# G ahead of the LoRA and gate matmuls, V behind them, in a gated linear attention layer

### Which function is being tuned?

```python
q, k = heads(h @ Wq), heads(h @ Wk)                 # 4 heads of 256
v    = heads(h @ Wv)                                # 4 heads of 512
gk   = log_sigmoid(h @ Wgk1 @ Wgk2 + bgk2) / 16
o    = gla_chunked(q, k, v, gk)                     # S = diag(exp(b_last)) S + k_state^T v ; o = q_g S + intra
g    = h @ Wg
o    = rms(o) * g_norm_w * silu(g)
x    = layernorm(x + o @ Wo)
W    = fake_quant(W)                                # 8 bits, per tensor, both FFN weights
x    = layernorm(x + ffn(x))                        # 1024 -> 4096 -> 1024, each with a LoRA of rank 16, gelu
```

### What was edited?

In each step TensorE does G (into R[1]) where V was, and V (into R[0]) where G was; the waits for weights and banks go with them. ScalarE takes the silu of G first and V's copy directly behind it; both halves of the gate's exponentials and the gate's input now stand ahead of the silu. The Q/K projection and VectorE's program are unchanged.

```diff
@@ TensorE
                     if qk_last:
-                        e.wait_ge(s["ve_q"], 4 * nq - 1)
+                        e.wait_ge(s["ve_q"], 4 * nq)
                     else:
-                        e.wait_ge(s["ac_v"], g)
+                        e.wait_ge(s["ac_g"], g)
                     if t == 0 and c == 0:
-                        e.wait_ge(s["wv%d" % h], 16)
+                        e.wait_ge(s["wg_%d" % h], 16)
                     for k in range(8):
-                        mm = e.matmul(out=R[0][:], lhsT=x0[:, k * 512 + c * 128:k * 512 + (c + 1) * 128],
-                                      rhs=wv[:, h * 4096 + k * 512:h * 4096 + (k + 1) * 512],
+                        mm = e.matmul(out=R[1][:], lhsT=x0[:, k * 512 + c * 128:k * 512 + (c + 1) * 128],
+                                      rhs=wg[:, h * 4096 + k * 512:h * 4096 + (k + 1) * 512],
                                       start=(k == 0), stop=(k == 7))
-                    mm.then_inc(s["pe_v"], 1)
+                    mm.then_inc(s["pe_g"], 1)
...
                     if qk_last:
-                        e.wait_ge(s["ve_q"], 4 * nq)
+                        e.wait_ge(s["ve_q"], 4 * nq - 1)
                     else:
-                        e.wait_ge(s["ac_g"], g)
+                        e.wait_ge(s["ac_v"], g)
...
-                    mm.then_inc(s["pe_g"], 1)
+                    mm.then_inc(s["pe_v"], 1)
@@ ScalarE
                     gate_out(GK_AT[u], (0,))
-                if g < NS:
-                    e.wait_ge(s["pe_v"], g + 1)
...
-                    e.activation(out=vt[g % 3], in_=R[0][:], func=AF.Copy, bias=0.0).then_inc(s["ac_v"], 1)
                 if u in GK_AT:
                     gate_out(GK_AT[u], (1,) if u in QK_AT else (0, 1))
...
                     e.activation(out=gs[g % 4], in_=R[1][:], func=AF.Silu).then_inc(s["ac_g"], 1)
+                if g < NS:
+                    e.wait_ge(s["pe_v"], g + 1)
...
+                    e.activation(out=vt[g % 3], in_=R[0][:], func=AF.Copy, bias=0.0).then_inc(s["ac_v"], 1)
```

More of the change, by code:

```diff
@@ L636, in _ @@
                     if qk_last:
-                        e.wait_ge(s["ve_q"], 4 * nq)
+                        e.wait_ge(s["ve_q"], 4 * nq - 1)
                     else:
-                        e.wait_ge(s["ac_g"], g)
+                        e.wait_ge(s["ac_v"], g)
                     if t == 0 and c == 0:
-                        e.wait_ge(s["wg_%d" % h], 16)
+                        e.wait_ge(s["wv%d" % h], 16)
                     for k in range(8):
-                        mm = e.matmul(out=R[1][:], lhsT=x0[:, k * 512 + c * 128:k * 512 + (c + 1) * 128],
-                                      rhs=wg[:, h * 4096 + k * 512:h * 4096 + (k + 1) * 512],
+                        mm = e.matmul(out=R[0][:], lhsT=x0[:, k * 512 + c * 128:k * 512 + (c + 1) * 128],
+                                      rhs=wv[:, h * 4096 + k * 512:h * 4096 + (k + 1) * 512],
                                       start=(k == 0), stop=(k == 7))
-                    mm.then_inc(s["pe_g"], 1)
+                    mm.then_inc(s["pe_v"], 1)
                     e.wait_ge(s["ve_q"], 16 * t + 4 * h + 4)
@@ L844, in _ @@
                     e.activation(out=gs[g % 4], in_=R[1][:], func=AF.Silu).then_inc(s["ac_g"], 1)
+                if g < NS:
+                    e.wait_ge(s["pe_v"], g + 1)
+                    if g >= 3 and ends(g - 3):
+                        e.wait_ge(s["pe_o"], g - 2)
+                    elif g >= 3:
+                        e.wait_ge(s["pe_kv"], 2 * nst(g - 3))
+                    e.activation(out=vt[g % 3], in_=R[0][:], func=AF.Copy, bias=0.0).then_inc(s["ac_v"], 1)
                 if u >= 0:
```

### What does the profiler show before the change?

One profiled execution on the slowest core, in us unless ns is written; L12 is line 12 of the kernel. 1 busy time (PEld: TensorE's weight loads), 2 busy tenths in 40 slices (PEclk: granted clock), 3 DMA queues, 4 the chain that ended last, 5 costly groups with the idle time before them and its releaser, 6 DMA issues.

```text
span 2033.1 us, 31507 instructions; the slowest of 8 cores (2027.3 to 2033.1 us)
## 1 busy us (share of the span) xinstructions
PE 1987.2 (98%) x9552; PEld 896.2 (44%) x9552; DVE 869.8 (43%) x1411; ACT 771.8 (38%) x1267; POOL 528.0 (26%) x723
## 2 busy tenths in 40 slices
PE   5999999999999999999999999999999999999998
PEld 2444444444444444444444444444444444444443
DVE  2567777777777777655102212320321223113202
ACT  3567655666666766640412104003022031040130
POOL 3322233222232223224700050330500501404200
PEclk9999999999999999999999999999999999999999
DMA  9947563657545454578447065173380570651631
GB/s 157 177 145 184 162 177 110 168 168 194 170 148 143 128 134 130 165 188 197 129 125 186 1 166 145 39 177 96 87 195 29 137 174 11 166 135 52 177 103 63
DMA packets 193840, 276.46 MB, mean 136 GB/s; under 512 B 111392, under 2 KB 136224, under 8 KB 191200
## 3 DMA queue, kind: packets, MB, share of 16 engines
q1 hardware_dynamic: 189776, 253.04, 45.1%
q0 software_dynamic: 3904, 21.40, 6.5%
HBM read 215.83 MB, written 54.53 MB: 133 GB/s over the span
## 4 chain that ended last, share of the span: by engine, by line
PE 92%; DMA 3%; DVE 2%; ACT 2%; issue 1%; DVEq 0%; POOL 0%; SPq 0%; ACTq 0%; POOLq 0%
PE r L778 22%; PE r L723 11%; PE r L550 10%; PE r L643 10%; PE r L621 9%; PE o L746 7%; PE r L746 7%; PE pt L746 3%; PE psc L746 3%; PE r L693 2%; PE o L673 2%; DMA mem<-WfcT 1%; PE o L678 1%; DMA wts<-Wk 1%; PE o L760 1%
## 5 line engine op out<-in xcount | busy, mean ns | idle before, releaser
L887 ACT ACTIVATE mem<-r,cols 128x512 bf16<-128x512 f32 x256 | 198.9, 777 | 798.3 <-PE r L778 798.3
L778 PE MATMUL r<-mem,wts 128*128 128x512 bf16 x2048 | 443.5, 379 | 0.6 <-ACT mem L887 0.6
L778 PEld LDWEIGHTS r<-mem,wts 128*128 128x128 bf16 x2048 | 200.3, 98 | 242.4 <-issue 1.0
L485 POOL TENSOR_SCALAR lnc<-lnc 128x1 f32<-128x1 f32 x64 | 33.1, 517 | 831.5 <-DVE lnc L1041 732.9
L643 PE MATMUL r<-wts,mem 128*128 128x512 bf16 x1024 | 242.6, 380 | 3.6 <-DVE mem L920 2.6
L621 PE MATMUL r<-wts,mem 128*128 128x512 bf16 x1024 | 241.9, 379 | 0.0
L550 PE MATMUL r<-mem,wts 128*128 128x512 bf16 x1024 | 236.1, 385 | 4.7 <-DVE mem L912 2.2
L723 PE MATMUL r<-wts,mem 128*128 128x512 bf16 x1024 | 222.2, 379 | 0.0
L1060 DVE TENSOR_TENSOR mem<-r,mem 128x512 f32<-128x512 f32 x64 | 44.2, 691 | 376.3 <-PE r L723 376.3
L746 PE MATMUL r<-mem 128*128 128x512 bf16 x640 | 190.8, 379 | 0.8 <-DVE mem L1078 0.8
L746 PE MATMUL o<-mem 128*128 128x512 bf16 x640 | 190.6, 379 | 0.6 <-DVE mem L1078 0.6
(11 more groups left out here) (95 smaller groups left out, 2108.9 us busy)
## 6 DMA issues: line engine op xcount, KB each, us to landing
mem<-wpj_s SPq DMA_DIRECT2D x120, 512.0 KB, 3.6
mem<-WfcT SPq DMA_DIRECT2D x64, 512.0 KB, 4.9
mem<-WpjT SPq DMA_DIRECT2D x64, 512.0 KB, 4.2
og_s<-mem SPq DMA_DIRECT2D x128, 128.0 KB, 4.4
mem<-xin SPq DMA_DIRECT2D x32, 512.0 KB, 7.1
y<-mem SPq DMA_DIRECT2D x31, 512.0 KB, 5.2
mem<-Wo SPq DMA_DIRECT2D x16, 512.0 KB, 5.6
wfc_s<-mem SPq DMA_DIRECT2D x32, 256.0 KB, 3.0
```

What stands on the lines that cost most here:

```text
L778: mm = e.matmul(out=R[o % 2][:], lhsT=wfc[:, k * 4096 + o * 128:k * 4096 + (o + 1) * 128], rhs=x1T[:, k * 512:(k + 1) * 512], start=(k == ...
L887: e.activation(out=h1[:, o * 512:(o + 1) * 512], in_=R[o % 2][:], func=AF.Gelu, scale=col(C_SF), bias=col(C_BFC + o)).then_inc(s["ac_h"], 1)
```

### What were the times without the change?

| what | value |
|---|---|
| median of 3 runs | 2036.21 us (2036.2 to 2038.23) |
| the profiled execution's own time | 2034.72 us |
| its span, slowest core | 2033.1 us (the cores: 2027.3 to 2033.1) |
| TensorE matmuls, busy | 1987.2 us (98%) |
| VectorE, busy | 869.8 us (43%) |
| ScalarE, busy | 771.8 us (38%) |
| share of TensorE in the chain of work that ended last | 92% |
| of that chain: L550, L643, L621 | 10%, 10%, 9% |

### Did it help?

Slower: a run takes 2.0% more time than it did.

The changed kernel took 2078.84 us (median) against 2036.24 us of the kernel before in the same comparison: a ratio of 1.0201, 95% interval 1.0187 to 1.0215, or 42.6 us more. One run of the four, far above the others (2289.75 us, with one die at a lower clock), is left out of the ratio.

A forecast was written before the change was run, and what follows sets the result against it. TensorE was taken to bound the kernel where the change acts, so only its new or removed waits count. 2036.2 + 33 + 1 - 2 gave about 2068 us, with a range of 2056 to 2080.

The forecast's parts named there:

- The main step: In the 31 steps behind a Q/K projection, G waits for VectorE's read of bank 1: 1.07 us each, 33 us.
- old waits that a later G would absorb: On TensorE, at most G's 3.6 us and part of the 7.2 us of L693 may go; 2 us taken back.
- the slack: In steady steps each bank keeps slack: eviction follows its matmuls, and a whole V or G block precedes the next use.
- The head of the projection: Bank 0 is now freed by V's copy behind the second block: about 0.1 us in some steps, under 1 us in all.

### Why was the prediction right, and what it did not see?

The kernel became slower by 42.6 us; 32 us had been forecast (2068 us against 2078.84), with the right cause. The measured time lies near the upper end of the range of 2056 to 2080, since the sum was too small in three places.

- The main step was that G, put first, must wait behind each Q/K projection for VectorE's read of the last K group, since both use PSUM bank 1, while V's 1.9 us used to hide that read. This is the main cause of the outcome. The changed kernel shows 36.2 us of idle time in front of G that end with that read, in 32 waits. Swapping the projection's banks in the kernel before, with nothing else of the change, gave the same 32 waits with 36.1 us and 2081.24 us. Keeping the old order only in the two steps behind each projection brought the time to 2040.42 us.
- The size of that step was set at 1.07 us, from V's old start to the end of the read plus an estimated 0.05 us to hand over. The hand-over measured 0.14 us (554.80 to 554.94), so a usual step lost 1.16 us, which makes 36 us and not 33 us of the 31 steps. The same wait stands at the first step as well, and five waits were longer than 1.0 us, by 4.3 us in all, where a scan started late and held up the read. Together the waits (36.2 us) and the lost overlap (32 x 0.16 = 5.1 us) come to 41.3 us.
- The sum took back 2 us for old waits that a later G would absorb. G's own 2.6 us were waits for the same K read behind V, and they did not go: behind the two projections with most of it the wait grew from 1.16 to 2.91 us and from 0.85 to 2.27 us, as nothing stood in front of G any more. The wait of the state update for the LoRA merge stayed (6.5 to 6.0 us), and new small waits came (2.7 us for the silu). Nothing net came back.
- The clock was no term of the sum. Its mean over the cores fell from 0.9986 to 0.9960, an estimated 3.6 to 5.4 us. On the profiled core three of the four dips of the first stage came directly behind new or longer waits (2.57 us for the silu, 2.91 and 2.27 us for the K read), and the fourth behind a wait for the LoRA merge, which the kernel before has too. With only the banks swapped in the kernel before, two dips followed the same two waits for the K read. This points to the new waits; no run took the dips away alone.
- The claim that the slack lasts in all steps but those directly behind a projection was wrong in a way that this measurement could not show. In the step behind the projection the silu stands behind both halves of the exponentials and a table load, and it ends too late for the following G. The trace of the kernel before could have told: there the silu ended at 530.66, and the first block of the next step had started at 529.77. In the changed kernel that G is late anyway, by the 1.16 us that the wait for the K read costs. When the banks were swapped in the changed kernel so that this wait vanished, the kernel still took 2059.7 us and G waited 22.1 us for the silu. With shorter exponentials as well it took 2043.6 us, while shorter exponentials alone left it at 2076.69 us. So undoing the main cause alone recovers 19 us of 43: a G that is already late hides the silu's delay, and the larger wait hides the smaller.
- The head of the projection, set at under 1 us, cost nothing: the wait there for a ScalarE eviction was 1.9 us before and 0.8 us after.

What stays open is the last 3 us of the kernel with the old order in two steps. Over the runs behind its ratio the mean clock is 0.9970, against 0.9980 of the kernel before, worth an estimated 2 us. On its profiled core one dip follows a wait of 2.57 us for the silu, which the kernel before does not have, and the waits for the LoRA merge grew from 6.5 to 9.2 us; neither was isolated.

The order on ScalarE can be read with the Trainium skill, the page "ScalarE: Activation LUTs", section "What ACT_TABLE_LOAD costs", which gives 1283 ns for a load and about 1380 ns more for a drain. The trace agrees with the first figure (1283 ns mean of 32 loads). It shows no drain of that length here: the load began at 557.49, 0.02 us after the exponentials ended, and the silu started 0.02 us after the load. Where the two differ the measurement decides, and the switch cost 1.3 us.

### What carries over to other kernels?

When two blocks that use two banks trade places, look at who used these banks last and first at every seam of the loop (where one kind of work follows another, as here a step behind a projection), not in the steady step: which block comes first decides which reader it can hide. Before undoing a wait, ask what it hides; an engine in order behind it (here ScalarE with exponentials and a table load ahead of an eviction) may be late by nearly as much. The name that the chain of waits gives to a step can be one of two that nearly tie (here a scan that ends at 554.22 and matmuls that end at 553.95, ahead of a read at 554.13), and moving it can make things worse.

### What did the runs show that was not expected?

Moving the two scans behind the K reads made the kernel 15 us slower (2094.08 us), although the chain of the changed kernel had put about 1.0 us of each of these steps down to a scan. The read's wait fell by 5.4 us only, mostly in the few steps where the scan had come late, and 23.4 us of waits for the silu came up. Also, a release across engines is not free at this scale: from the end of the read to the start of G passed 0.14 us, and from the modelled end of the K matmuls to the start of the read 0.18 us, which together are over a quarter of the 1.16 us that a step lost.
